# Linear attention with the output one step later, and keys made from two rectified parts with the addition on GpSimd

### What does this kernel compute?

```python
q = jax.nn.softmax(q, axis=-1)
k = jax.nn.elu(k) + 1.0
k_cumsum = jnp.cumsum(k, axis=2)
context = jnp.einsum('bhnd,bhne->bhnde', k, v)
context = jnp.cumsum(context, axis=2)
context = context / (k_cumsum[..., None] + EPS)
attn = jnp.einsum('bhnd,bhnde->bhne', q, context)
out = attn.transpose(0, 2, 1, 3).reshape(b, t, dim)
return out @ Wo.T + bo
```

### What does the change do?

The output of a tile gets a lag of its own, 4, and stands ahead of the projection in TensorE's list instead of at the end of the step; its copy on ScalarE and the rest term on VectorE (`output_low`) move ahead too. Every stage behind it moves by one step, and the state has three buffers in place of two. ScalarE makes relu(-k), relu(k), and exp of minus the first, and GpSimd adds the two; VectorE no longer takes part. Two loads near the end of the kernel share one semaphore, which VectorE waits for once for both.

```diff
-        cx_sb = lay(2, CT, DH)
+        cx_sb = lay(3, CT, DH)
...
-        AT_SCORES, AT_WO, AT_QK, AT_XF, AT_CUM, AT_LOGITS, AT_ROUTE, AT_QUEUE = 3, 4, 2, 5, 1, 6, 7, 8
+        AT_SCORES, AT_OUT, AT_WO, AT_QK, AT_XF, AT_CUM, AT_LOGITS, AT_ROUTE, AT_QUEUE = 3, 4, 5, 2, 6, 1, 7, 8, 9
...
+            def keys(t):
+
+                pool.wait_ge(kr_ready, t + 1)
+                pool.wait_ge(ke_ready, t + 1)
+                nc.gpsimd.tensor_tensor(qk[:, t % QK_RING, C:2 * C], kexp[:, t % 2], krelu[:, t % 2],
+                                        ALU.add).then_inc(kp_ready, 1)
+
...
                     key_sum(step)
+                    keys(step)
...
                     wo(step - AT_WO)
+                if tile_at(step, AT_OUT) is not None:
+                    output(step - AT_OUT)
                 if step < NT:
                     project(step)
...
+                group = routed_at(step, AT_XF)
+                if group is not None:
+                    turn_xf(2 * group, step)
                 if tile_at(step, AT_CUM) is not None:
                     cumulate(step - AT_CUM)
                 if tile_at(step, AT_QK) is not None:
                     turn_qk(step - AT_QK)
-                group = routed_at(step, AT_XF)
-                if group is not None:
-                    turn_xf(2 * group, step)
-                if c is not None:
-                    output(c)
                 if group is not None:
                     turn_xf(2 * group + 1, step)
...
+                    nc.scalar.activation(kexp[:, t % 2], ps[:, KV_BANK, 0:C], ACT.Relu, scale=-1.0
+                                         ).then_inc(kn_ready, 1)
                     nc.scalar.activation(krelu[:, t % 2], ps[:, KV_BANK, 0:C], ACT.Relu).then_inc(kr_ready, 1)
-                    nc.scalar.activation(kexp[:, t % 2], ps[:, KV_BANK, 0:C], ACT.Exp).then_inc(ke_ready, 1)
+                    act.wait_ge(kn_ready, t + 1)
+                    nc.scalar.activation(kexp[:, t % 2], kexp[:, t % 2], ACT.Exp, scale=-1.0).then_inc(ke_ready, 1)
...
-            def keys(t):
-
-                dve.wait_ge(kr_ready, t + 1)
-                dve.wait_ge(ke_ready, t + 1)
-                nc.vector.scalar_tensor_tensor(qk[:, t % QK_RING, C:2 * C], kexp[:, t % 2], 1.0, krelu[:, t % 2],
-                                               ALU.min, ALU.add).then_inc(kp_ready, 1)
...
+                if tile_at(step, AT_OUT) is not None:
+                    output_low(step - AT_OUT)
                 if step < NT:
                     features(step)
                 if tile_at(step, AT_CUM) is not None:
                     denominators(step - AT_CUM)
-                if step < NT:
-                    keys(step)
                 if tile_at(step, AT_WO) is not None:
                     residual(step - AT_WO)
-                if tile_at(step, AT_SCORES) is not None:
-                    output_low(step - AT_SCORES)
...
-            z_in = loaded + [esem(f"z_in{i}") for i in range(len(loaded), NT // 2)]
+            z_in = loaded + [esem(f"z_in{i}") for i in range(len(loaded), NT // 2 - 1)]
+            z_in.append(z_in[-1])
```

More of the change, by code:

```diff
@@ L1256, in build @@
         tn_low, o_low, oh_ready = (lsem(n) for n in "tn_low o_low oh_ready".split())
-        rs_ready = lsem("rs_ready")
+        rs_ready, kn_ready = lsem("rs_ready"), lsem("kn_ready")
         lt_kept, lg_turned = lsem("lg_t_kept"), lsem("lg_turned")
@@ L1444, in output @@
                             h = slice(r * DH, (r + 1) * DH)
-                            pe.matmul(ps[h, OUT_BANK, d], cx_sb[h, (c - 1) % 2, ct], qk_cm[h, c % 2, ct],
+                            pe.matmul(ps[h, OUT_BANK, d], cx_sb[h, (c - 1) % 3, ct], qk_cm[h, c % 2, ct],
                                       start=True, stop=False, skip_group_check=True)
@@ L1558, in keep_state @@
                 act.wait_ge(cx_done, c + 1)
-                if c >= 1:
-                    act.wait_ge(o_done, c)
-                nc.scalar.activation(cx_sb[:, c % 2], ps[:, STATE_BANK, 0:CT * DH].rearrange("p (c n) -> p c n", c=CT),
+                if c >= 2:
+                    act.wait_ge(o_done, c - 1)
+                nc.scalar.activation(cx_sb[:, c % 3], ps[:, STATE_BANK, 0:CT * DH].rearrange("p (c n) -> p c n", c=CT),
                                      ACT.Copy).then_inc(cx_kept, 1)
@@ L1577, in _ @@
                             ins.then_inc(xf_ready, 1)
+                c = tile_at(step, AT_OUT)
+                if c is not None:
+                    act.wait_ge(o_done, c + 1)
+                    if c >= 2:
+                        act.wait_ge(p_done, c - 1)
+                    nc.scalar.activation(o_hi[:, c % 2], ps[:, OUT_BANK, 0:C].rearrange("p (c n) -> p c n", c=CT),
+                                         ACT.Copy).then_inc(o_kept, 1)
                 t = tile_at(step, 0)
@@ L1602, in _ @@
                     keep_xf(2 * group)
[L1603 to L1609, removed]
                 if group is not None:
@@ L1971, in _ @@
                 for t in range(NT):
-                    dve.wait_ge(z_in[t // 2], 16 + (32 * (E // IN_RING) if t // 2 < len(loaded) else 0))
+                    dve.wait_ge(z_in[t // 2], 16 + (32 * (E // IN_RING) if t // 2 < len(loaded) else 16 if t // 2 >= NT // 2 - 2 else 0))
                     nc.vector.scalar_tensor_tensor(yg[:, t], yg[:, t], keep_c[:, t:t + 1], t_tm[:, t],
```

### What does the profiler show before the change?

The page is one execution under the profiler, slowest core; times in us unless marked ns, Lnnn a source line. Parts: engine busy times, 40 slices in busy tenths (PEclk is TensorE's granted clock), DMA queues, the critical chain, the costliest instruction groups (busy, mean ns, idle before and its releaser), DMA issues. The chain is left out here.

```text
span 1214.4 us, 24294 instructions
## 1 busy us (share of the span) xinstructions
PE 1109.2 (91%) x9916; PEld 483.7 (40%) x9916; DVE 1021.6 (84%) x1323; ACT 936.9 (77%) x1125; POOL 133.8 (11%) x102
## 2 busy tenths in 40 slices
PE   6379999999999999999999999999899978988655
PEld 3222223232332323323323233232488867766443
DVE  7799999999999999999999999999445557988443
ACT  3679999999999999999999999999745523554312
POOL 0011010110101101101011010100000020021243
PEclk9579999999999999999999999999999988999668
DMA  3261010110110101101001011400000010002035
GB/s 111 57 220 36 1 36 11 27 36 1 36 36 2 36 1 36 36 2 36 16 21 36 1 36 36 154 1 1 1 1 1 1 70 1 2 20 95 23 111 172
DMA packets 26668, 47.29 MB, mean 39 GB/s; under 512 B 5316, under 2 KB 15249, under 8 KB 25663
## 3 DMA queue, kind: packets, MB, share of 16 engines
q1 hardware_dynamic: 23744, 41.45, 11.6%
q0 software_dynamic: 1728, 3.25, 0.8%
q10 hardware_dynamic: 1088, 1.05, 0.3%
HBM read 35.12 MB, written 12.10 MB: 39 GB/s over the span
## 5 line engine op out<-in xcount | busy, mean ns | idle before, releaser
L884 DVE SCALAR_TENSOR_TENSOR front_arena<-t_tm,cols_sb 128x1024 f32<-128x1024 f32 x512 | 641.5, 1298 | 2.8 <-PEq L812 2.3
L830 PE MATMUL ps<-front_arena,pbw_sb 64*64 64x512 f32 x4096 | 484.2, 602 | 9.0 <-DVE front_arena L893 5.2
L926 ACT ACTIVATE front_arena<-ps,cols_sb 128x1024 f32<-128x1024 f32 x384 | 420.9, 1120 | 39.1 <-PE ps L830 39.1
L830 PEld LDWEIGHTS ps<-front_arena,pbw_sb 64*64 64x64 f32 x4096 | 136.2, 132 | 350.6 <-ACT front_arena L926 222.1
L850 PE MATMUL ps<-front_arena,pbw_sb 128*32 128x512 f32 x2048 | 246.1, 598 | 0.0
L914 ACT ACTIVATE front_arena<-front_arena 128x1024 f32<-128x1024 f32 x224 | 237.9, 1062 | 4.2 <-DVE front_arena L884 4.2
L926 ACT ACTIVATE front_arena<-ps,pb_merged 128x1024 f32<-128x1024 f32 x128 | 144.9, 1132 | 0.0
L796 POOL TENSOR_SCALAR t_tm<-t_tm,negs 128x1024 f32<-128x1024 f32 x15 | 69.1, 4609 | 629.0 <-DMA t_tm<-log_offsets 629.0
L893 DVE TENSOR_SCALAR front_arena<-front_arena 128x1024 f32<-128x1024 f32 x160 | 109.2, 682 | 0.0
L850 PEld LDWEIGHTS ps<-front_arena,pbw_sb 128*32 128x32 f32 x2048 | 53.4, 109 | 128.6 <-issue 78.6
L837 PE MATMUL ps<-yp,alpha 64*64 64x512 bf16 x512 | 50.7, 376 | 0.0
(11 more groups left out here) (259 smaller groups left out, 1223.4 us busy)
## 6 DMA issues: line engine op xcount, KB each, us to landing
t_tm<-log_offsets SPq DMA_DIRECT2D x64, 256.0 KB, 4.6
expert_in<-front_arena SPq DMA_DIRECT2D x4, 514.0 KB
tail_arena<-expert_in SPq DMA_DIRECT2D x16, 128.5 KB, 2.3
x_cm<-in_x_cm SPq DMA_DIRECT2D x2, 1024.0 KB, 6.3
mlp_w_sb<-in_mlp_t SPq DMA_DIRECT2D x2, 1024.0 KB, 6.1
ew_a_sb<-in_ew_t SPq DMA_DIRECT2D x1, 2048.0 KB, 12.7
token_out<-front_arena SPq DMA_DIRECT2D x4, 512.0 KB
mlp_w_sb<-in_ew_t SPq DMA_DIRECT2D x1, 2048.0 KB, 7.3
```

The source lines that it names most:

```text
L830: last = pe.matmul(ps[i * HID:(i + 1) * HID, bank(s) + j, :], w2[r], h1[r, i * IB:(i + 1) * IB], start=True, stop=not merged(s))
L884: nc.vector.scalar_tensor_tensor(z1[:, s % Z_RING], tab[b][0][:, f, :].unsqueeze(1).to_broadcast([P, W, W]), cols[:, C_W1:C_W1 + 1], tab[b ...
L926: nc.scalar.activation(h2[:, s % H2_RING].rearrange("p j n -> p (j n)"), ps[:, bank(s):bank(s) + 2, :].rearrange("p a n -> p (a n)"), ACT. ...
```

### What were the times without the change?

| what | us |
|---|---|
| time, median of 3 (lowest, highest) | 1215.69 (1211.28, 1216.01) |
| the profiled execution's own time | 1216.2 |
| its span | 1214.4 |
| TensorE busy, whole span | 1109.2 (91%) |
| VectorE busy, whole span | 1021.6 (84%) |
| ScalarE busy, whole span | 936.9 (77%) |
| GpSimd busy, whole span | 133.8 (11%) |
| from 1020 to 1120 us, in five stretches of 20: VectorE busy | 18.11, 17.90, 17.80, 17.70, 17.49 |
| the same stretches: TensorE busy | 18.91, 19.07, 17.64, 18.23, 17.44 |
| the same stretches: GpSimd busy | 2.03, 1.77, 2.34, 5.81, 2.34 |

### What happened to the run time?

The kernel needs nearly the same time, 0.3% more.

The changed kernel took 1219.03 us (median of 17 runs, 1216.24 to 1220.85) against 1216.01 us for the kernel before (17 runs, 1211.28 to 1217.67). The ratio is 1.003, with a 95% interval of 1.002 to 1.004: slower by 3 us, small but clear of noise. The forecast, 1214.5 us, was about 1 us faster.

The account below looks back on a forecast made before the run. The prediction took VectorE's list and a TensorE loop through mask and score banks to share the step. Gains of 8 to 11 us against 7 to 11 us given back, net about -1 us, made 1214.5 us, range 1207 to 1221.

Parts of the forecast that it names:

- this wait: TensorE before the scores, waiting for ScalarE's copy of turned queries that the output's matmuls used to cover: about 1 us a step.
- a plain step of 7.8 us: Estimated length of a step without routing after the change, slower by 0.3 to 0.4 us than 7.44 us.
- ScalarE comes 0.3 to 0.4 us late through its longer list: ScalarE reaches the copy of turned queries later by one more activation and a wait, an estimated 0.3 to 0.4 us.
- The way to the slower side: Late copy holds every step; square root and table loads delay VectorE's list, 0.6 us a step: 1223 us, chance 0.14.
- VectorE's work as a gain on the path: VectorE work and waits removed, 22.8 us, overlap and are at most half on the path: 8 to 11 us gained.
- VectorE's join of the keys: Work removed from VectorE's list: 0.42 us a tile, 6.7 us over 16 tiles.
- waits of TensorE for the mask: Wait before the projection, 7.5 us in all, expected nearly to vanish, filled by the output's matmuls of about 1.34 us.
- waits of VectorE for the output's copy: Wait of 8.6 us in VectorE's list, expected nearly to vanish, lying largely in the steps that drain the pipeline.
- a loop of TensorE's: Loop through the mask and the score banks, said to share the 7.44 us plain step with VectorE's list.
- the drain as a gain of 3 to 4 us: Part of the 8 to 11 us gain placed in the steps that drain the pipeline: 3 to 4 us.
- the extra lag as under 1 us: Cost of the output's extra lag, together with the shared semaphore at the end: under 1 us.
- GpSimd's addition is off the path: Adding the keys on GpSimd, nearly idle and with a step of slack, was said not to be on the path.

### Why was the prediction wrong?

**The main cause.** The changed kernel is 3 us slower because the output of a tile got a lag and a place of its own: with these alone, and the old keys, the kernel took 1218.52 us (ratio 1.0035 to the kernel before), with the new keys alone 1214.40 us (ratio 0.9997). The loss has two parts. In the steps, a ScalarE copy that used to hide came onto TensorE's path. The turned queries are copied by ScalarE (0.60 us) before the scores can use them; before, 1.34 us of the output's matmuls ran meanwhile. With the output moved ahead of the projection TensorE idles there for 0.91 us in a plain step (one without routing), 11.5 us in all. In exchange it no longer waits 0.35 us for the mask, and the plain step went from 7.44 to 7.99 us. Making the copy twice showed that it sets the time: 9 us more in the changed kernel, 2 us more in the old order, where a plain step did not change. The other part is the drain, the last tile's way to the end of the stage: 0.9 us more in this pair of traces, and up to 3.6 us more at a like clock (below). With the output's matmuls put back behind the turn of the queries and the lag kept, the wait for the copy fell to 2.4 us and a plain step to 7.43 us, and yet the kernel took 1217.30 us (ratio 1.0025), with a drain of 46.80 us: covering the copy again is not enough.

**Right: the mechanism of the loss.** The forecast named this wait, about 1 us a step; it measured 0.91. It named a plain step of 7.8 us; it is 7.99, since the 0.35 us of the mask's wait was all that the change removed from it. The forecast's reason for part of the wait, that ScalarE comes 0.3 to 0.4 us late through its longer list, was too large: with the copy moved ahead of the query exponential the wait fell only to 0.78 us. That part is a mis-sized term. The way to the slower side that the forecast named began with the late copy, and put the kernel at 1223 us.

**Wrong: VectorE's work as a gain on the path.** This is the step that failed. The forecast took as removed 6.7 us of VectorE's join of the keys, 7.5 us of waits of TensorE for the mask and 8.6 us of waits of VectorE for the output's copy, and counted 8 to 11 us of the sum as gained. It held that VectorE's list, busy for 6.86 of 7.44 us, and a loop of TensorE's share the plain step. But the new keys alone left the plain step at 7.43 us: VectorE's busy time in it fell by 0.34 us, and over the stage its wait for the output's copy grew from 8.6 to 13.8 us. What bound the step was the other loop: the output's matmuls, the scores, the mask, and the projection that waits for the mask. VectorE's list held the mask only by the output's copy and rest term, which come before it, and by no more than 0.12 us: the mask starts 0.96 us after the scores do, and 0.84 us in the changed kernel, where it waits for the scores alone. The row of that wait stood in front of the forecast, and it was counted as a gain to come instead of as the sign that VectorE had slack. The Trainium skill's "Perfetto Trace Analysis", section "Identifying the Most-Contended Engine", says to find the bottleneck by occupancy (for TensorE by other measures than its matmuls' busy share) and to optimise the most-contended engine first. VectorE had 92% in that step and a cut of its work brought nothing, so here the measurement decides against a reading by VectorE's share alone; TensorE, busy for 7.09 of the 7.44 us and waiting for the mask for the other 0.35, had the path. The section "Optimization Strategy" of the same page, which looks for the gaps on that engine and for what ends them, agrees with the trace: the gap before the rest term, ended by ScalarE's copy of the output, went from 0.21 to 0.55 us.

**Wrong: the drain as a gain of 3 to 4 us, and the extra lag as under 1 us.** The drain lost 0.9 us. The first half of the thought held: the last mask comes 17.65 us after tile 15's query maximum, where it came after 19.86, a gain of 2.2 us. Then 3.1 us are given back. The kernel before, in the drain (L1635 mask, L1756 rest term, L1646 residual):

```profile
1134.45 1.23 DVE L1635 TENSOR_TENSOR tail_arena<-ps,consts_sb 128x1024 f32<-128x1024 f32 x1 [0.54 <-PE ps L1417]
...
1136.38 0.42 DVE L1646 TENSOR_TENSOR t_tm<-ps,t_tm 128x256 f32<-128x256 f32 x1 [0.70 <-PE ps L1461]
...
1139.15 0.42 DVE L1756 TENSOR_TENSOR o_lo<-ps,o_hi 128x256 fp32r<-128x256 f32 x1 [1.67 <-ACT o_hi L1608]
...
1140.98 0.42 DVE L1646 TENSOR_TENSOR t_tm<-ps,t_tm 128x256 f32<-128x256 f32 x1
```

The changed kernel (L1646 mask, L1760 rest term, L1657 residual, L1469 output projection, L1453 output):

```profile
1133.56 1.23 DVE L1646 TENSOR_TENSOR tail_arena<-ps,consts_sb 128x1024 f32<-128x1024 f32 x1 [1.67 <-PE ps L1425]
...
1136.50 0.42 DVE L1760 TENSOR_TENSOR o_lo<-ps,o_hi 128x256 fp32r<-128x256 f32 x1 [1.72 <-ACT o_hi L1591]
...
1136.84 0.41 DVE L1657 TENSOR_TENSOR t_tm<-ps,t_tm 128x256 f32<-128x256 f32 x1
...
1137.40 0.35 PE L1469 MATMUL ps<-z_hi,o_hi 128*128 128x256 f32 x1 [0.22 <-DVE t_tm L1657]
...
1138.27 0.42 PE L1453 MATMUL ps<-tail_arena 32*32 32x128 f32 x8
...
1140.24 0.42 DVE L1760 TENSOR_TENSOR o_lo<-ps,o_hi 128x256 fp32r<-128x256 f32 x1 [2.05 <-ACT o_hi L1591]
1140.58 0.41 DVE L1657 TENSOR_TENSOR t_tm<-ps,t_tm 128x256 f32<-128x256 f32 x1
...
1143.20 0.42 DVE L1657 TENSOR_TENSOR t_tm<-ps,t_tm 128x256 f32<-128x256 f32 x1
```

The last tile's output (1138.27) stands in TensorE's list behind the output projection of the tile before it (1137.40). That one waits for that tile's rest term (1136.50) and, last, for a residual (1136.84) that the new order puts behind the rest term in VectorE's list. So mask to rest term takes 6.68 us, where it took 4.70. Behind it, the residual of the tile before and its statistics now also fall between the last rest term and the last residual: 2.96 us, where it was 1.83. No experiment isolated this; it is read from the two traces. The Trainium skill's "TensorE: Matmul & The Clock Gate", section "Architectural detail: the array is 16× 32×32, not 1× 128×128", has VectorE strictly first in, first out, and names weight loads as what TensorE's queue can pull ahead of matmuls in flight. These rows agree: the output's matmuls start behind those of the projection, 3.5 us after the mask has ended (1134.79).

The two drains did not run at a like clock: from 1130 to 1140 us TensorE was granted 0.65 and 0.66 of full in the kernel before, and 1.00 in the changed one. Over all traces at hand, from tile 15's query maximum to the last indices:

| kernel | order | drain, us | mean granted clock in it |
|---|---|---|---|
| before | old | 41.64 | 0.74 |
| before, copy made twice | old | 41.67 | 0.74 |
| before, new keys alone | old | 41.69 | 0.75 |
| changed | new | 42.55 | 0.78 |
| changed, old keys | new | 42.89 | 0.84 |
| changed, copy ahead of the query exponential | new | 45.24 | 0.75 |

At the clock that the old order had, the new one took 3.6 us more in the one trace that shows it. No run held the clock still, so what the lag costs in the drain is known only as 0.9 to 3.6 us.

**Right: GpSimd's addition is off the path**, and so is the shared semaphore: the new keys alone, which had both, changed nothing. In the changed kernel the one more activation on ScalarE does show: with the old keys the plain step takes 7.85 us in place of 7.99. The two additions of a step run in 0.72 to 0.75 us each. The Trainium skill's "SBUF — State Buffer", section "SBUF: two separate sides", has GpSimd and VectorE block each other where, among other cases, the VectorE operation has two SBUF inputs and the GpSimd operation reads SBUF. In the plain step the addition falls beside VectorE operations with at most one tensor input in SBUF, and they did not become longer (0.42 us before, 0.41 to 0.42 after), which agrees.

**What the sum missed.** Gains of 8 to 11 us against losses of 7 to 11 us were both priced from sums of waits, and their difference was named as -1 us; the loss came about as forecast (11.5 us of idle time, 9.6 more than before) and the gain did not. Step by step it is another sum, with the old order (copy made twice) to compare with: plain steps +2.2 us (tile 4 to 8), the steps with routing and the one before them -0.4, drain +0.9, filling +0.2, together +3.0, of which the drain is the term that moves with the clock.

### What carries over to other kernels?

Work that ran while another engine prepared the next input covered that engine's time; moved elsewhere, it uncovers it. List what ran in that gap, and price the gap at the other engine's full time. A wait inside the list of a busy engine is a sign of slack: here, taking work out of that list lengthened the wait, and the chain behind it kept its length. One more stage of lag costs in the drain where a list puts the last tile's work behind a wait of the tile before it.

### What was not expected of the hardware?

The granted clock of TensorE falls to half in short stretches at the start and the end of this stage, and not in the same ones each time. From 1010 to 1020 us the kernel before stood at 0.71 and 0.61 of full, and with the copy made twice at 1.00; tile 2 to 3 took 8.43 us in the one and 7.07 us in the other. Of 35 runs of the kernel before, the 18 with a mean granted clock of 0.956 to 0.958 took 1213.0 us on average, and the 14 of 0.952 to 0.953 took 1217.0 us. The changed kernel's 8 runs of 0.956 to 0.958 took 1217.7 us and its 7 of 0.953 took 1219.8 us, so at a like clock it is about 5 or about 3 us slower, and the 3 us of the medians depend on the mix. One pair of profiles can thus be off by more than the 3 us that were sought, and such a sum of steps is as good as the clocks of its stretches are alike.
